# Conv stage of a conv–attention–RNN kernel: decode and means in two column groups of 64 with 256 tokens each, sums of the gated tiles on GpSimd, normalising on 128 partitions

## The chip, the cores and the metric

One core of one Trainium2 chip runs the whole kernel in one launch. The metric is the device time of one execution in microseconds (us); lower is better.

## What is computed

The reference takes `x` of shape (32, 64, 32, 32), group-normalises it, and passes it through a convolution layer, an attention layer and a recurrent layer. The change lies in the first of these. With L = 1024 tokens per image and a model width of 512:

```python
h = einsum('bdl,de->ble', u, W_enc) + b_enc            # 64 channels -> 512
y = causal_conv(h, K of 32 taps) + D * h
y = gelu(y)
g = y @ W_glu + b_glu                                  # 512 -> 1024
g = g[..., :512] * sigmoid(g[..., 512:])
h = layernorm(h + g) * ln_gamma + ln_beta              # over the 512 channels
out = h @ W_dec + b_dec                                # 512 -> 64 channels
```

The rest of the kernel adds `x` to `out`, and goes on with attention and the recurrence over the tokens.

## The kernel before

`prepare` loads the weights, computes the convolution taps and the statistics of the group norm. `conv` (lines 345 to 787) is the convolution layer. Its unit of work is a block of 512 tokens; two images (2048 tokens, four blocks) are a group, so there are 16 groups `g` and 64 blocks `b = 4 g + j`. Channels lie on the partitions: the 512 channels are four tiles `m` of 128 channels by 512 tokens.

Each engine runs its own hand-written order of work, `step(...)`, once per block, driven by `schedule`; the engines meet through semaphores only. `step` on TensorE issues, in this order: the first gated-unit products (24 f16 matmuls), decode of the previous block's tile 3, 12 products of tile 1 (`value`), `squares` of the previous block, 12 products (`gate`), then the Toeplitz matmuls of a block four ahead in four portions (`toeplitz`, 32 small matmuls each) between the decode of tile 0 and the products of tile 2, decode of tile 1, two encode parts around the products of tile 3, and decode of tile 2. A matmul of float32 operands appears in the trace as two records.

How the layer norm and the decode are done together, which is what the change touches:

- `gated_sum` (VectorE, lines 718 to 733) makes the tile `sv` = h + gated product, 128 x 512 float32, in two buffers (`m % 2`).
- `decode` (TensorE, L506 to L510) multiplies `sv` with `w.wc` (128 x 128): columns 0 to 63 are the decode weights with gamma and the mean folded in, columns 64 to 127 all hold 1/512. After the four tiles, the accumulator `D[0]` has the decoded channels on partitions 0 to 63 and the mean of `sv`, once per row, on partitions 64 to 127.
- `square` (ScalarE, L586 to L589) makes `sq` = `sv` squared; GpSimd (L662 to L672) adds the four squares into `qs`, three adds per block; `squares` (TensorE, L512 to L515) multiplies `qs` with a 128 x 128 matrix of 1/512, so that `D[1]` has the mean square on every partition.
- `decoded` (ScalarE, L591 to L596) copies the decoded half to `dec` and writes the square of the mean to `rs`, each 64 x 512. `variance` (VectorE, L735 to L738) subtracts. Once per group `deviation` (ScalarE, L598 to L605) takes Ln and Exp of `rs`, 64 x 2048, and `finish` (VectorE, L740 to L749) multiplies `dec` by `rs` and adds bias and `x` into `xo`, image by image, 64 x 1024.
- SyncE loads `x` a second time into `xo` at `j == 1` (L407 to L413), then issues the copy of encoded tiles `conv_z` (L414 to L422), then the 16 transfers of `stack` (L427 to L438). GpSimd stores `xo` to the tensor `conv_tokens` (L673 to L677), which the next stage reads.

Of the kernel before, what the change touches and what calls it, by code (L numbers as in the profile page):

```python
# [13 lines left out]
P = 128  # L14
# [91 lines left out]
def prepare(nc, i, w, bank, kp_d):  # L106

    with ExitStack() as ctx:
# [12 lines left out]
        with nc.allow_non_contiguous_dma(reason="per-channel vectors, 2 KB each"), nc.Block() as block:  # L121
# [25 lines left out]
            def _(pool):  # L147
# [41 lines left out]
            def _(pe):  # L189
# [8 lines left out]
                for c in range(CH):  # L198
                    mm = pe.matmul(bank[2][:, 0:C], t.onesq[:, :], w.wc[:, c, 0:C], start=(c == 0), stop=(c == CH - 1))
                mm.then_inc(s.cs, 1)  # L200
# [19 lines left out]
            def _(dve):  # L220
# [97 lines left out]

                dve.wait_ge(s.wts_in, 16 * 9)
                link(dve.tensor_scalar(w.enc_hi[:, :], t.wenc[:, :], WSC, None, ALU.mult))  # L320
# [9 lines left out]

                link(dve.memset(w.wc[:, :, C:P], 1.0 / DM))
                for c in range(CH):
                    ins = dve.tensor_scalar(w.wc[:, c, 0:C], t.wdec[:, c, :], t.gam[:, c:c + 1], None, ALU.mult)
                link(dve.tensor_copy(t.wdec2[:, :, 0:C], t.wdec[:, :, :]))
# [3 lines left out]
                for c in range(CH):  # L338
                    dve.tensor_tensor(w.wc[:, c, 0:C], w.wc[:, c, 0:C], t.csum[:, :], ALU.subtract)
                link(dve.tensor_tensor(w.bdec[C:P, :], bank[3][C:P, 0:1], t.bdec0[C:P, :], ALU.add))  # L340

# [7 lines left out]
def conv(nc, i, w, bank, t_d):  # L349


    R, D, G = bank[0:2], bank[2:4], bank[4:8]
    KK = 4
    STEP = 8
    FIRST, LOOPED, LAST = 3, 56, 4 * GN
    with ExitStack() as ctx:
        t = alloc(nc, ctx, "conv", dict(
            xio=([P, GB, L], F32), u=([P, GT], F16), zs=([P, 2, NT, BK], F32), z=([P, NT, NT, BK], F32), zw=([P, COLS], F32), zz=([P, 2, COLS], F32),
            y=([P, NT, BK], F32), hi=([P, NT, NT, BK], F16), lo=([P, NT, NT, BK], F16),
            th=([P, 2, BK], F32), sv=([P, 2, BK], F32), sq=([P, 2, BK], F32), qs=([P, BK], F32), dec=([P, NT, BK], F32),  # L360
            rs=([P, NT, BK], F32)))
        xin, xo = t.xio[0:C, :, :], t.xio[C:P, :, :]
        dec, rs = t.dec[C:P, :, :], t.rs[C:P, :, :]
# [4 lines left out]
        s = sems(nc, ctx, "conv", "xin0 xin1 xo0 xo1 zc0 zc1 st0 st1 u nl z_ps z_sb xt tp_ps gelu yt hi lo glu th gl sv sq pool "  # L368
                                  "stk0 stk1 dec vps dout var ln rstd ml fin passed sp_passed")
# [24 lines left out]
        with nc.Block() as block:  # L394
            @block.sync
            def _(sp):
# [6 lines left out]
                def step(g, j, par, prev, glu, high, nxt, enc, norm):  # L403
# [4 lines left out]
                    if glu and j == 1:  # L408
                        for e in range(GB):
                            reached(sp, stored[e], g * 16)  # L410
# [35 lines left out]
            def _(pe):  # L446
# [115 lines left out]
            def _(act):  # L562
# [23 lines left out]
                def square(b, m):  # L586
                    act.wait_ge(s.sv, b * CH + m + 1)
                    reached(act, s.pool, b * 3 + (-1, 0, 1, 1)[m])
                    act.activation(t.sq[:, m % 2, :], t.sv[:, m % 2, :], ACT.Square).then_inc(s.sq, 1)  # L589

                def decoded(g, b, j):  # L591
                    act.wait_ge(s.dec, (b + 1) * CH)
                    if j == 0:
                        reached(act, s.fin, g * GB)
                    act.activation(dec[:, j, :], D[0][0:C, :], ACT.Copy)
                    act.activation(rs[:, j, :], D[0][C:P, :], ACT.Square).then_inc(s.dout, 1)  # L596

                def deviation(g):  # L598

                    act.preload_act_table_set("natural_log_exp_and_others")  # L600
                    act.wait_ge(s.var, (g + 1) * NT)
                    act.activation(rs, rs, ACT.Ln, bias=w.lneps[C:P, :]).then_inc(s.ln, 1)
# [55 lines left out]
            @block.gpsimd  # L658
            def _(pool):
                def step(g, j, par, prev, glu, high, nxt, enc, norm):  # L660
                    b = g * 4 + j
                    if prev:  # L662
                        pool.wait_ge(s.sq, b * CH)
                        pool.wait_ge(s.pool, (b - 1) * 3 + 2)
                        pool.tensor_tensor(t.qs[:, :], t.qs[:, :], t.sq[:, 1, :], ALU.add).then_inc(s.pool, 1)
                    if glu:
                        pool.wait_ge(s.sq, b * CH + 2)
                        reached(pool, s.vps, b)
                        pool.tensor_tensor(t.qs[:, :], t.sq[:, 0, :], t.sq[:, 1, :], ALU.add).then_inc(s.pool, 1)  # L669
                        pool.wait_ge(s.sq, b * CH + 3)  # L670
                        pool.wait_ge(s.pool, b * 3 + 1)
                        pool.tensor_tensor(t.qs[:, :], t.qs[:, :], t.sq[:, 0, :], ALU.add).then_inc(s.pool, 1)  # L672
                    if prev and j == 0:  # L673
                        for e in range(GB):
                            pool.wait_ge(s.fin, (g - 1) * GB + e + 1)
                            dst = t_d[(g - 1) * GB + e] if isinstance(g, int) else t_d[bass.ds((g - 1) * GB + e, 1)].squeeze(0)
                            pool.dma_start(dst, xo[:, e, :]).then_inc(stored[e], 16)  # L677
                schedule(pool, step)
                for e in range(GB):
                    pool.wait_ge(stored[e], 16 * GN)  # L680

            @block.vector
            def _(dve):
# [36 lines left out]
                def gated_sum(g, b, par, j, m):  # L720
# [8 lines left out]
                    reached(dve, s.dec, b * CH + m - 1)  # L729
                    reached(dve, s.sq, b * CH + m - 1)  # L730
                    if j == 0:
                        dve.wait_ge(z_copied[m % 2], (g * 2 + m // 2 + 1) * 16)
                    dve.tensor_tensor(t.sv[:, m % 2, :], th, cell(t.z, par, m, j), ALU.add).then_inc(s.sv, 1)  # L733

                def variance(b, j):  # L735
                    dve.wait_ge(s.dout, b + 1)
                    dve.wait_ge(s.vps, b + 1)
                    dve.tensor_tensor(rs[:, j, :], D[1][C:P, :], rs[:, j, :], ALU.subtract).then_inc(s.var, 1)  # L738

                def finish(g):  # L740
# [4 lines left out]
                    for e in range(GB):  # L745
                        dve.wait_ge(xo_in[e], (g + 1) * 16)
                        o = xo[:, e, :]
                        dve.scalar_tensor_tensor(out=o, in0=dec[:, 2 * e:2 * e + 2, :].rearrange("p n l -> p (n l)"), scalar=w.bdec[C:P, :],
                                                 in1=o, op0=ALU.add, op1=ALU.add).then_inc(s.fin, 1)  # L749
# [40 lines left out]
def conv_weights(nc, ctx):  # L790

    return alloc(nc, ctx, "cw", dict(
        toep=([P, 2 * CH, Q, Q], F32), enc_hi=([P, DM], F16), enc_lo=([P, DM], F16),
        glu_hi=([P, CH, 2 * DM], F16), glu_lo=([P, CH, 2 * DM], F16), wc=([P, CH, P], F32),
        mean512=([P, P], F32), lneps=([P, 1], F32), benc=([P, CH], F32), bglu=([P, 2 * CH], F32),
        bdec=([P, 1], F32), gscale=([C, B], F32), gshift=([C, B], F32)))
# [1247 lines left out]
```

## Time and profile before

| | |
|---|---|
| median of 3 runs | 4286.66 us (4282.85 to 4289.26) |
| the profiled execution's own time | 4286.8 us |
| its span in the profile | 4285.2 us |
| mean granted TensorE clock | 0.862 of full speed |
| TensorE matmul busy | 3439.2 us (80%) |
| VectorE busy | 2433.5 us (57%) |
| ScalarE busy | 1711.6 us (40%) |
| GpSimd busy | 521.8 us (12%) |

The profile is of one execution. Busy time of a matmul includes its way through the array, so the records of back-to-back matmuls overlap; what one costs in a full stream is the distance of its start to the next start. In the views below, PE is TensorE, PEld its weight loads, DVE is VectorE, ACT is ScalarE, POOL is GpSimd, SP is SyncE. Two numbers such as `128*64 128x512` on a matmul are rows and columns of the weights, and partitions and elements of the moving operand. A form `x64` in the timeline is 64 records of one line run together, with the start of the first.

### The profile page before, as it was taken

The page shows a single profiled execution, that of the slowest core. Times are in us where ns is not written, and L with a number is a line of the kernel's source. Part 1 is how long each engine was busy: PE and PEld are TensorE (multiplying, and loading weights), DVE is VectorE, ACT ScalarE, POOL GpSimd, SP SyncE. Part 2 cuts the span into 40 slices and gives each one's busy share as a digit, 9 for nine tenths or more (in the row PEclk, how much of TensorE's full clock was granted, in tenths as well). Part 3 has the DMA queues.
Part 4 walks back from the last instruction along what each step waited for, and adds up shares of the span by engine and source line. Part 5 has one row for each costly group of instructions (what it writes and reads, how often), then busy time and mean ns, then how long its engine had stood idle before and what let it go on. Part 6 is the DMA issues. An engine that isn't in the chain of part 4 may idle for free. (4 is left out here: it accounts for less than half of the span.)

```text
span 4285.2 us, 106668 instructions
## 1 busy us (share of the span) xinstructions
PE 3439.2 (80%) x42622; PEld 1931.6 (45%) x42622; DVE 2433.5 (57%) x3696; ACT 1711.6 (40%) x3362; POOL 521.8 (12%) x475
## 2 busy tenths in 40 slices
PE   0489999999999999999984655599999986555554
PEld 0244454444544445444431345466666652222222
DVE  7256766666676666766535743388888854211211
ACT  0234444444444444444423300055555544333332
POOL 0001111111111111111112100022222210000000
PEclk9689999999999999999997656699999998555555
DMA  6544444445444444443405100000000000000000
GB/s 124 106 126 112 115 119 113 122 110 126 117 107 126 106 122 116 119 124 99 109 15 117 43 4 5 9 11 10 15 10 10 15 6 0 0 20 20 0 20 20
DMA packets 119704, 285.61 MB, mean 67 GB/s; under 512 B 42795, under 2 KB 51123, under 8 KB 115219
## 3 DMA queue, kind: packets, MB, share of 16 engines
q1 hardware_dynamic: 115923, 269.07, 25.1%
q0 software_dynamic: 3392, 10.89, 1.1%
q8 instruction: 301, 4.93, 0.5%
q14 instruction: 88, 0.72, 0.1%
HBM read 49.02 MB, written 25.37 MB: 17 GB/s over the span
## 5 line engine op out<-in xcount | busy, mean ns | idle before, releaser
L481 PE MATMUL ps<-conv_hi,cw_glu_hi 128*128 128x512 f16 x2048 | 778.1, 380 | 2.2 <-DVE conv_lo L717 2.2
L482 PE MATMUL ps<-conv_lo,cw_glu_hi 128*128 128x512 f16 x2048 | 776.2, 379 | 0.0
L483 PE MATMUL ps<-conv_hi,cw_glu_lo 128*128 128x512 f16 x2048 | 776.2, 379 | 0.0
L1926 PE MATMUL ps<-rn_yx,fw_vw 128*32 128x32 f32 x4096 | 329.6, 252 | 317.6 <-ACT rn_yx L1937 315.4
L1926 PEld LDWEIGHTS ps<-rn_yx,fw_vw 128*32 128x32 f32 x4096 | 192.3, 140 | 455.0 <-ACT rn_yx L1937 452.6
L1937 ACT ACTIVATE rn_yx<-ps 64x32 f32<-64x32 f32 x1024 | 195.6, 191 | 426.3 <-PE ps L1926 426.1
L474 PE MATMUL ps<-conv_zz,cw_toep 64*32 64x64 f32 x16384 | 294.4, 223 | 57.8 <-DMA conv_zz<-conv_zw 43.4
L474 PEld LDWEIGHTS ps<-conv_zz,cw_toep 64*32 64x32 f32 x16384 | 253.9, 110 | 182.9 <-issue 182.9
L713 DVE STREAM_TRANSPOSE conv_y<-conv_zw 128x512 f32<-128x512 f32 x256 | 159.4, 680 | 294.1 <-ACT conv_zw L573 293.4
L481 PEld LDWEIGHTS ps<-conv_hi,cw_glu_hi 128*128 128x128 f16 x2048 | 200.0, 98 | 264.2 <-issue 48.1
L482 PEld LDWEIGHTS ps<-conv_lo,cw_glu_hi 128*128 128x128 f16 x2048 | 200.5, 98 | 261.8 <-issue 64.5
L1945 DVE TENSOR_SCALAR rn_yx<-fw_xn 64x512 f32 (+1 forms) x64 | 37.7, 589 | 484.2 <-PE ps L1926 483.7
L583 ACT ACTIVATE conv_th<-ps,cw_bglu 128x512 f32<-128x512 f32 x256 | 174.9, 683 | 336.6 <-PE ps L483 336.4
L483 PEld LDWEIGHTS ps<-conv_hi,cw_glu_lo 128*128 128x128 f16 x2048 | 200.4, 98 | 241.7
L573 ACT ACTIVATE conv_zw<-ps 128x512 f32<-128x512 f32 x256 | 150.4, 596 | 372.9 <-PE ps L474 301.1
L510 PE MATMUL ps<-conv_sv,cw_wc 128*128 128x512 f32 x512 | 268.0, 605 | 3.5 <-DVE conv_sv L733 3.5
L589 ACT ACTIVATE conv_sq<-conv_sv 128x512 f32<-128x512 f32 x256 | 160.9, 628 | 269.2 <-DVE conv_sv L733 269.2
L724 DVE TENSOR_SCALAR conv_th<-conv_th 128x512 f32<-128x512 f32 x256 | 106.5, 416 | 282.1 <-ACT conv_th L583 282.1
L706 DVE STREAM_TRANSPOSE conv_zw<-conv_zs 128x512 f32<-128x512 f32 x256 | 256.1, 1120 | 0.8 <-DVE conv_y L713 0.7
L717 DVE SCALAR_TENSOR_TENSOR conv_lo<-conv_y,conv_hi 128x512 f16<-128x512 f32 x256 | 228.8, 935 | 44.1 <-ACT conv_hi L578 44.1
L669 POOL TENSOR_TENSOR conv_qs<-conv_sq 128x512 f32<-128x512 f32 x64 | 111.0, 1734 | 1007.0 <-ACT conv_sq L589 1007.0
L1604 POOL TENSOR_TENSOR at_e<-at_e,at_sm 128x512 f32<-128x512 f32 x128 | 133.5, 1048 | 532.1 <-DVE at_sm L1663 532.1
(336 smaller groups left out, 5592.6 us busy)
## 6 DMA issues: line engine op xcount, KB each, us to landing
conv_zz<-conv_zw SPq DMA_DIRECT2D x768, 132.0 KB, 2.4
conv_z<-conv_zs SPq DMA_DIRECT2D x64, 1024.0 KB, 5.0
conv_zz<-conv_zw SPq DMA_DIRECT2D x256, 131.9 KB, 2.4
conv_xio<-in_x_dram SPq DMA_DIRECT2D x64, 256.0 KB, 4.0
prep_xall<-in_x_dram SPq DMA_DIRECT2D x8, 1024.0 KB, 28.8
conv_tokens<-conv_xio POOLq DMA_DIRECT2D x32, 256.0 KB, 2.9
aw_x<-conv_tokens SPq DMA_DIRECT2D x8, 1024.0 KB, 22.3
attn_residual<-tn_res SPq DMA_DIRECT2D x32, 256.0 KB, 3.1
```

The source lines that it names most:

```text
L474: mm = pe.matmul(out, w.toep[C * r:C * r + C, 2 * c + q, ch, :], zz[C * r:C * r + C, q, ch, :, 1:], start=True, stop=True)
L481: pe.matmul(o, w.glu_hi[:, k, col], cell(t.hi, par, k, j), start=(k == 0), stop=False)
L482: pe.matmul(o, w.glu_hi[:, k, col], cell(t.lo, par, k, j), start=False, stop=False)
L483: return pe.matmul(o, w.glu_lo[:, k, col], cell(t.hi, par, k, j), start=False, stop=(k == CH - 1))
L510: pe.matmul(D[0], w.wc[:, m, :], t.sv[:, m % 2, :], start=(m == 0), stop=(m == CH - 1)).then_inc(s.dec, 1)
L583: act.activation(t.th[:, m % 2, :], G[2 * (m % 2) + 1], ACT.Tanh, scale=0.5 / SC, bias=w.bglu[:, CH + m:CH + m + 1]).then_inc(s.th, 1)
L589: act.activation(t.sq[:, m % 2, :], t.sv[:, m % 2, :], ACT.Square).then_inc(s.sq, 1)
L706: dve.transpose(zw[:, :, n // 2, 1 + 16 * (n % 2):17 + 16 * (n % 2)].rearrange("p i k -> p k i"), t.zs[:, c % 2, n, :].rearrange("p (k l) ...
L713: dve.transpose(t.y[:, n, :], zo[:, 16 * n:16 * n + 16, :].rearrange("p k i -> p (k i)")).then_inc(s.yt, 1)
L717: dve.scalar_tensor_tensor(out=cell(t.lo, par, c, n), in0=t.y[:, n, :], scalar=YSC, in1=cell(t.hi, par, c, n), op0=ALU.mult, op1=ALU.subtr ...
L1926: mm = pe.matmul(ps[k:k + Q, n % 8, 0:B], f.vw[:, k:k + Q], t.yx[:, n, :], start=True, stop=True)
L1937: act.activation(t.yx[0:C, (n + 1) % NCH, :], ps[0:C, n % 8, 0:B], ACT.Sigmoid).then_inc(s.y, 1)
```

## The change

`w.wc` shrinks to the 64 decode columns. A decode becomes two matmuls of 64 weight columns and 256 tokens: the first 256 tokens of the block come out on partitions 0 to 63, the others on partitions 64 to 127, of the first 256 columns of `D[0]`. GpSimd also sums the four `sv` tiles (three more adds per block, `qs` has two planes), and `squares` becomes four matmuls of 64 weight columns and 256 tokens: mean in columns 0 to 255 of `D[1]`, mean square in columns 256 to 511. ScalarE squares the mean in a step of its own after that, on 128 x 256. `dec`, `rs` and `xo` hold 128 partitions and half the elements, so the second load of `x` and the store of `xo` are two transfers per image in place of one. `gated_sum` waits in addition for the add that last read its buffer. The bias `b_dec` is loaded to both halves.

```diff
@@ prepare @@
-                pool.dma_start(t.bdec0[C:P, :], i.L0_conv_b_dec.rearrange("(p a) -> p a", a=1)).then_inc(s.wts_in, 16)
+                for h in range(2):
+                    pool.dma_start(t.bdec0[C * h:C * h + C, :], i.L0_conv_b_dec.rearrange("(p a) -> p a", a=1)).then_inc(s.wts_in, 16)
...
-                link(dve.memset(w.wc[:, :, C:P], 1.0 / DM))
...
@@ conv, sync @@
+        def halves(x):
+
+            return x.rearrange("c (n u i) -> c n u i", u=2, i=HK)
...
-                            sp.dma_start(xo[:, e, :], src.rearrange("c h w -> c (h w)")).then_inc(xo_in[e], 16)
+                            src = halves(src.rearrange("c h w -> c (h w)"))
+                            for u in range(2):
+                                sp.dma_start(xo[C * u:C * u + C, e, :].rearrange("p (n i) -> p n i", i=HK), src[:, :, u, :]).then_inc(xo_in[e], 16)
@@ conv, tensor @@
-                    pe.matmul(D[0], w.wc[:, m, :], t.sv[:, m % 2, :], start=(m == 0), stop=(m == CH - 1)).then_inc(s.dec, 1)
+                    for u in range(2):
+                        mm = pe.matmul(D[0][C * u:C * u + C, 0:HK], w.wc[:, m, :], t.sv[:, m % 2, HK * u:HK * u + HK], start=(m == 0), stop=(m == CH - 1))
+                    mm.then_inc(s.dec, 1)
 
                 def squares(b):
-                    pe.wait_ge(s.pool, (b + 1) * 3)
+                    pe.wait_ge(s.pool, (b + 1) * 6)
                     reached(pe, s.var, b)
-                    pe.matmul(D[1], w.mean512[:, :], t.qs[:, :], start=True, stop=True).then_inc(s.vps, 1)
+                    for k in range(2):
+                        for u in range(2):
+                            mm = pe.matmul(D[1][C * u:C * u + C, HK * k:HK * k + HK], w.mean512[:, :], t.qs[:, k, HK * u:HK * u + HK], start=True, stop=True)
+                    mm.then_inc(s.vps, 1)
@@ conv, scalar @@
-                    act.activation(dec[:, j, :], D[0][0:C, :], ACT.Copy)
-                    act.activation(rs[:, j, :], D[0][C:P, :], ACT.Square).then_inc(s.dout, 1)
+                    act.activation(dec[:, j, :], D[0][:, 0:HK], ACT.Copy).then_inc(s.dout, 1)
+
+                def mean_square(b, j):
+                    act.wait_ge(s.vps, b + 1)
+                    act.activation(rs[:, j, :], D[1][:, 0:HK], ACT.Square).then_inc(s.sqm, 1)
...
                     if glu:
                         square(b, 0)
+                    if prev:
+                        mean_square(b - 1, (j - 1) % 4)
@@ conv, gpsimd @@
                     if prev:
+                        pool.wait_ge(s.sv, b * CH)
+                        pool.wait_ge(s.pool, (b - 1) * 6 + 4)
+                        pool.tensor_tensor(t.qs[:, 0, :], t.qs[:, 0, :], t.sv[:, 1, :], ALU.add).then_inc(s.pool, 1)
                         pool.wait_ge(s.sq, b * CH)
-                        pool.wait_ge(s.pool, (b - 1) * 3 + 2)
-                        pool.tensor_tensor(t.qs[:, :], t.qs[:, :], t.sq[:, 1, :], ALU.add).then_inc(s.pool, 1)
+                        pool.tensor_tensor(t.qs[:, 1, :], t.qs[:, 1, :], t.sq[:, 1, :], ALU.add).then_inc(s.pool, 1)
...
-                            pool.dma_start(dst, xo[:, e, :]).then_inc(stored[e], 16)
+                            for u in range(2):
+                                pool.dma_start(halves(dst)[:, :, u, :], xo[C * u:C * u + C, e, :].rearrange("p (n i) -> p n i", i=HK)).then_inc(stored[e], 16)
@@ conv, vector @@
                     reached(dve, s.sq, b * CH + m - 1)
+                    reached(dve, s.pool, (b - 1) * 6 + (3, 5, 7, 7)[m])
...
-                    dve.wait_ge(s.dout, b + 1)
-                    dve.wait_ge(s.vps, b + 1)
-                    dve.tensor_tensor(rs[:, j, :], D[1][C:P, :], rs[:, j, :], ALU.subtract).then_inc(s.var, 1)
+                    dve.wait_ge(s.sqm, b + 1)
+                    dve.tensor_tensor(rs[:, j, :], D[1][:, HK:BK], rs[:, j, :], ALU.subtract).then_inc(s.var, 1)
```

On TensorE, the place between the products of tile 1 and the Toeplitz portions of one block of the loop, before:

```order
L483 MATMUL ps<-conv_hi,cw_glu_lo 128x512
L515 MATMUL ps<-conv_qs,cw_mean 128x512 [waits conv_var,conv_pool]
L481 MATMUL ps<-conv_hi,cw_glu_hi 128x512
...
L474 MATMUL ps<-conv_zz,cw_toep 32x64 x31
L510 MATMUL ps<-conv_sv,cw_wc 128x512 [waits conv_dout,conv_sv]
L474 MATMUL ps<-conv_zz,cw_toep 32x64 [waits conv_z_sb]
```

and after:

```order
L489 MATMUL ps<-conv_hi,cw_glu_lo 128x512
L525 MATMUL ps<-conv_qs,cw_mean 64x256 [waits conv_var,conv_pool]
L525 MATMUL ps<-conv_qs,cw_mean 64x256 x3
L487 MATMUL ps<-conv_hi,cw_glu_hi 128x512
...
L480 MATMUL ps<-conv_zz,cw_toep 32x64 x31
L517 MATMUL ps<-conv_sv,cw_wc 64x256 [waits conv_dout,conv_sv]
L517 MATMUL ps<-conv_sv,cw_wc 64x256
L480 MATMUL ps<-conv_zz,cw_toep 32x64 [waits conv_z_sb]
```

One 128-column matmul becomes two (decode) or four (squares) of 64 columns in the same place of the order; nothing else on TensorE moves.

On GpSimd, the adds of one block of the loop, before:

```order
L665 TENSOR_TENSOR conv_qs<-conv_qs,conv_sq 128x512 [waits conv_pool]
...
L669 TENSOR_TENSOR conv_qs<-conv_sq 128x512 [waits conv_vps,conv_sq]
...
L672 TENSOR_TENSOR conv_qs<-conv_qs,conv_sq 128x512 [waits conv_pool]
```

and after:

```order
L681 TENSOR_TENSOR conv_qs<-conv_qs,conv_sv 128x512 [waits conv_pool]
L683 TENSOR_TENSOR conv_qs<-conv_qs,conv_sq 128x512 [waits conv_sq]
...
L687 TENSOR_TENSOR conv_qs<-conv_sv 128x512 [waits conv_vps,conv_sv]
L689 TENSOR_TENSOR conv_qs<-conv_sq 128x512 [waits conv_sq]
...
L692 TENSOR_TENSOR conv_qs<-conv_qs,conv_sv 128x512 [waits conv_pool]
L694 TENSOR_TENSOR conv_qs<-conv_qs,conv_sq 128x512 [waits conv_sq]
```

Each add of a square has an add of the gated tile directly ahead of it.

## Rows read from the trace of the kernel before

**Rows 1.** The page's first line: the span.

```profile
span 4285.2 us, 106668 instructions
```

**Rows 2.** Windows: us, busy PE, PEld, DVE, ACT, POOL, PEclk, DMA share, GB/s.

```profile
700.00:1100.00 400.00, 399.97 (x4659) 197.42 (x4658) 266.04 (x361) 188.83 (x293) 61.44 (x45) 1.00 0.44 114
```

**Rows 3.** Line L510: duration ns min/median/max, first and last start.

```profile
L510 PEld LDWEIGHTS ps<-conv_sv,cw_wc x512: 186/190/190, 255.8 to 2230.5; 128*128 128x128 f32 x171
```

**Rows 4.** Timeline of PE in one conv block: start us, us, engine, line.

```profile
1203.52 0.38 PE L482 MATMUL ps<-conv_lo,cw_glu_hi 128*128 128x512 f16 x1
1203.74 0.38 PE L483 MATMUL ps<-conv_hi,cw_glu_lo 128*128 128x512 f16 x1
1204.05 1.10 PE L474 MATMUL ps<-conv_zz,cw_toep 64*32 64x64 f32 x64
...
1216.59 1.02 PE L510 MATMUL ps<-conv_sv,cw_wc 128*128 128x512 f32 x2
1217.45 0.38 PE L481 MATMUL ps<-conv_hi,cw_glu_hi 128*128 128x512 f16 x1
...
1226.08 1.02 PE L515 MATMUL ps<-conv_qs,cw_mean 128*128 128x512 f32 x2
...
1230.65 1.13 PE L510 MATMUL ps<-conv_sv,cw_wc 128*128 128x512 f32 x2
1231.71 1.10 PE L474 MATMUL ps<-conv_zz,cw_toep 64*32 64x64 f32 x64
```

**Rows 5.** Timeline of PE in the attention stage, where 64-column float32 matmuls run.

```profile
3093.75 1.02 PE L1381 MATMUL ps<-at_vb,aw_taps 128*128 128x512 f32 x2
3094.70 1.94 PE L1414 MATMUL ps<-at_a1t,at_n 128*64 128x512 f32 x8
3096.47 1.03 PE L1416 MATMUL ps<-at_vc,aw_wout 128*64 128x512 f32 x4
3097.33 1.89 PE L1414 MATMUL ps<-at_a1t,at_n 128*64 128x512 f32 x8
3099.05 1.03 PE L1416 MATMUL ps<-at_vc,aw_wout 128*64 128x512 f32 x4
3100.00 1.09 PE L1390 MATMUL ps<-aw_ident,at_e 128*128 128x128 f32 x8
```

**Rows 6.** Timeline of DVE in the same conv block.

```profile
1219.30 0.69 DVE L733 TENSOR_TENSOR conv_sv<-conv_th,conv_z 128x512 f32<-128x512 f32 x1
1219.91 2.95 DVE L717 SCALAR_TENSOR_TENSOR conv_lo<-conv_y,conv_hi 128x512 f16<-128x512 f32 x3
```

**Rows 7.** Timeline of POOL at the same time.

```profile
1220.82 1.50 POOL L665 TENSOR_TENSOR conv_qs<-conv_qs,conv_sq 128x512 f32<-128x512 f32 x1 [6.04 <-ACT conv_sq L589]
```

**Rows 8.** Line L669, an add of the same size: duration ns min/median/max.

```profile
L669 POOL TENSOR_TENSOR conv_qs<-conv_sq x64: 1262/1265/2712, 262.8 to 2219.0; 128x512 f32<-128x512 f32 x64
```

**Rows 9.** Timeline of SP around the second load of x (step j = 1).

```profile
1292.91 1.23 SPq L413 DMA_DIRECT2D conv_xio<-in_x_dram  x2
1294.76 0.69 SPq L422 DMA_DIRECT2D conv_z<-conv_zs  x1
```

**Rows 10.** Line L422: from issue to landing.

```profile
DMA to landing us min/median/max: 4.4/5.0/7.1
```

**Rows 11.** Timeline of ACT: the encode output of step j = 0, one block earlier.

```profile
1273.11 1.27 ACT L566 ACTIVATE conv_zs<-ps,cw_benc 128x512 f32<-128x512 f32 x2 [0.60 <-PE ps L458]
```

**Rows 12.** Timeline of the end of the conv stage, after the last block.

```profile
2234.12 0.69 DVE L738 TENSOR_TENSOR conv_rs<-ps,conv_rs 64x512 f32<-64x512 f32 x1 [3.75 <-PE ps L515]
2234.85 2.00 ACT L602 ACTIVATE conv_rs<-conv_rs,cw_lneps 64x2048 f32<-64x2048 f32 x1 [0.77 <-DVE conv_rs L738]
...
2238.82 2.29 DVE L743 TENSOR_TENSOR conv_dec<-conv_dec,conv_rs 64x2048 f32<-64x2048 f32 x1 [4.00 <-ACT conv_rs L604]
2241.14 2.49 DVE L748 SCALAR_TENSOR_TENSOR conv_xio<-conv_dec,cw_bdec,conv_xio 64x1024 f32<-64x1024 f32 x2
...
2243.93 0.54 POOL L677 DMA_DIRECT2D conv_tokens<-conv_xio  x1 [0.66 <-DVE conv_xio L748]
```

More of the change, by code:

```diff
@@ L198, in _ @@
                 for c in range(CH):
-                    mm = pe.matmul(bank[2][:, 0:C], t.onesq[:, :], w.wc[:, c, 0:C], start=(c == 0), stop=(c == CH - 1))
+                    mm = pe.matmul(bank[2][:, 0:C], t.onesq[:, :], w.wc[:, c, :], start=(c == 0), stop=(c == CH - 1))
                 mm.then_inc(s.cs, 1)
@@ L338, in _ @@
                 for c in range(CH):
-                    dve.tensor_tensor(w.wc[:, c, 0:C], w.wc[:, c, 0:C], t.csum[:, :], ALU.subtract)
-                link(dve.tensor_tensor(w.bdec[C:P, :], bank[3][C:P, 0:1], t.bdec0[C:P, :], ALU.add))
+                    dve.tensor_tensor(w.wc[:, c, :], w.wc[:, c, :], t.csum[:, :], ALU.subtract)
+                link(dve.tensor_tensor(w.bdec[:, :], bank[3][:, 0:1], t.bdec0[:, :], ALU.add))
 def reached(eng, sem, value):
@@ L353, in conv @@
     KK = 4
+    HK = BK // 2
     STEP = 8
@@ L357, in conv @@
         t = alloc(nc, ctx, "conv", dict(
[L358 removed]
+            xin=([C, GB, L], F32), xo=([P, GB, L // 2], F32), u=([P, GT], F16), zs=([P, 2, NT, BK], F32), z=([P, NT, NT, BK], F32), zw=([P, COLS], F32), zz=([P, 2, COLS], F32),
             y=([P, NT, BK], F32), hi=([P, NT, NT, BK], F16), lo=([P, NT, NT, BK], F16),
[L360 to L363, printed above, removed]
+            th=([P, 2, BK], F32), sv=([P, 2, BK], F32), sq=([P, 2, BK], F32), qs=([P, 2, BK], F32), dec=([P, NT, HK], F32),
+            rs=([P, NT, HK], F32)))
+        xin, xo, dec, rs = t.xin[:, :, :], t.xo[:, :, :], t.dec[:, :, :], t.rs[:, :, :]
         zw = t.zw[:, :].rearrange("p (i e k) -> p i e k", i=Q, e=GB)
@@ L367, in conv @@
         XT = KK + 1
-        s = sems(nc, ctx, "conv", "xin0 xin1 xo0 xo1 zc0 zc1 st0 st1 u nl z_ps z_sb xt tp_ps gelu yt hi lo glu th gl sv sq pool "
+        s = sems(nc, ctx, "conv", "xin0 xin1 xo0 xo1 zc0 zc1 st0 st1 u nl z_ps z_sb xt tp_ps gelu yt hi lo glu th gl sv sq pool sqm "
                                   "stk0 stk1 dec vps dout var ln rstd ml fin passed sp_passed")
@@ L662, in step @@
                     if prev:
+                        pool.wait_ge(s.sv, b * CH)
+                        pool.wait_ge(s.pool, (b - 1) * 6 + 4)
+                        pool.tensor_tensor(t.qs[:, 0, :], t.qs[:, 0, :], t.sv[:, 1, :], ALU.add).then_inc(s.pool, 1)
                         pool.wait_ge(s.sq, b * CH)
-                        pool.wait_ge(s.pool, (b - 1) * 3 + 2)
-                        pool.tensor_tensor(t.qs[:, :], t.qs[:, :], t.sq[:, 1, :], ALU.add).then_inc(s.pool, 1)
+                        pool.tensor_tensor(t.qs[:, 1, :], t.qs[:, 1, :], t.sq[:, 1, :], ALU.add).then_inc(s.pool, 1)
                     if glu:
+                        pool.wait_ge(s.sv, b * CH + 2)
+                        reached(pool, s.vps, b)
+                        pool.tensor_tensor(t.qs[:, 0, :], t.sv[:, 0, :], t.sv[:, 1, :], ALU.add).then_inc(s.pool, 1)
                         pool.wait_ge(s.sq, b * CH + 2)
-                        reached(pool, s.vps, b)
-                        pool.tensor_tensor(t.qs[:, :], t.sq[:, 0, :], t.sq[:, 1, :], ALU.add).then_inc(s.pool, 1)
+                        pool.tensor_tensor(t.qs[:, 1, :], t.sq[:, 0, :], t.sq[:, 1, :], ALU.add).then_inc(s.pool, 1)
+                        pool.wait_ge(s.sv, b * CH + 3)
+                        pool.wait_ge(s.pool, b * 6 + 2)
+                        pool.tensor_tensor(t.qs[:, 0, :], t.qs[:, 0, :], t.sv[:, 0, :], ALU.add).then_inc(s.pool, 1)
                         pool.wait_ge(s.sq, b * CH + 3)
-                        pool.wait_ge(s.pool, b * 3 + 1)
-                        pool.tensor_tensor(t.qs[:, :], t.qs[:, :], t.sq[:, 0, :], ALU.add).then_inc(s.pool, 1)
+                        pool.tensor_tensor(t.qs[:, 1, :], t.qs[:, 1, :], t.sq[:, 0, :], ALU.add).then_inc(s.pool, 1)
                     if prev and j == 0:
@@ L745, in finish @@
                     for e in range(GB):
-                        dve.wait_ge(xo_in[e], (g + 1) * 16)
+                        dve.wait_ge(xo_in[e], (g + 1) * 32)
                         o = xo[:, e, :]
-                        dve.scalar_tensor_tensor(out=o, in0=dec[:, 2 * e:2 * e + 2, :].rearrange("p n l -> p (n l)"), scalar=w.bdec[C:P, :],
+                        dve.scalar_tensor_tensor(out=o, in0=dec[:, 2 * e:2 * e + 2, :].rearrange("p n l -> p (n l)"), scalar=w.bdec[:, :],
                                                  in1=o, op0=ALU.add, op1=ALU.add).then_inc(s.fin, 1)
```

16 lines of the change are left out of this document (8 added, 8 removed).

## The prediction

> **What bounds the kernel now.** I read the share of busy time by slices first, then the windows, then the order of TensorE's work in one block. The span is 4285.2 us [rows 1]; this execution's own time is 4286.8 us, 0.1 us above the median of the three runs, so the sum below is made against 4286.8 and holds for the median as well. In a window of 400 us in the middle of the conv stage TensorE has a matmul in flight for 399.97 us at a granted clock of 1.00, the 2.4 GHz level [rows 2]. VectorE is busy for 266 us of it, ScalarE for 189, GpSimd for 61. So conv is bound by TensorE's stream alone, and every other engine has a third of its time or more to spare. The first and last decode start 1974.7 us apart [rows 3], over 64 blocks 30.9 us each: one microsecond per block is 1.5% of the kernel.
>
> In such a stream the cost of an instruction is the distance to the next start. An f16 matmul costs 0.22 us. A decode, two records, costs 1217.45 - 1216.59 = 0.86 us, `squares` the same by its equal form. Between two Toeplitz portions, where the weights change shape, a decode costs 1231.71 - 1230.65 = 1.06 us. Entering a Toeplitz portion costs 0.31 us in place of 0.22: 0.09 us for the change of shape [rows 4].
>
> **What the change does on TensorE.** The trace has the new form elsewhere: the attention stage runs float32 matmuls of 64 weight columns in pairs, one of each pair in either half of the columns, with different moving data [rows 5]. Eight records (L1414, two pairs) take 3099.05 - 3097.33 = 1.72 us and four (one pair, L1416) 3097.33 - 3096.47 = 0.86. A single 128-column matmul of two records and as many tokens also takes 0.86. So the two halves of a pair run side by side, for the price of one. Three extras show. From the last 128-column matmul into the pairs it takes 3094.70 - 3093.75 = 0.95, so 0.09 to enter. The first eight records take 1.77 where the later eight take 1.72: 0.05 for the first weights, which nothing hides. Leaving takes 3100.00 - 3099.05 = 0.95, so 0.09 again. With 256 tokens in place of 512 a pair streams for 0.43 us. Per block:
>
> - Decodes of tiles 1, 2 and 3 stand between 128-column f16 matmuls. After: 0.09 + 0.05 + 0.43 + 0.09 = 0.66, and up to 0.02 for roundings and the restart of the f16 stream. I take 0.68: 0.18 us saved each, 0.54 together.
> - The decode of tile 0 stands between Toeplitz portions and pays both changes today. After: 0.05 + 0.43 + 0.09 = 0.57, so 1.06 - 0.57 = 0.49; I take 0.48.
> - `squares` is two pairs one after the other: 0.09 + 0.05 + 0.86 + 0.09 = 1.09 and the same 0.02, so 1.11: 0.25 us lost.
>
> The sum is 0.77 us per block. In the last four blocks, which have no Toeplitz portions, decode 0 saves 0.18 and the sum is 0.47. Together 60 x 0.77 + 4 x 0.47 = 48.1 us. The first Toeplitz and encode jobs, ahead of block 0, are not touched.
>
> **The end of the stage** is a chain with nothing beside it [rows 12]. Variance, Ln, Exp, the multiplication and the two additions work on half the elements per partition: Ln and Exp take 2238.82 - 2234.85 = 3.97 us, after it 2.0; the multiplication 2.29, after it 1.15; the two additions 2.49, after it 1.25; variance 0.69, after it 0.4. That is 4.6 us less (halving is a bound from above for a fixed part of each instruction; I take 4.0). Against it: one more add ahead of the last `squares` (1.26 [rows 8], of which the wait for the square hides half, so 0.6), `squares` 0.25, squaring the mean behind it 0.4 (before, it lay beside the wait), one more store issue 0.54. I take the difference as 2.2 us gained, between 0 and 4.
>
> **What lies beside other work and costs nothing.**
>
> - GpSimd: three more adds of 1.26 us each [rows 8], 61 us busy in 400 become some 110. They matter only to who waits for them. `squares` now waits for the sixth add. The last gated tile is ready at 1219.30 + 0.69 = 1219.99 [rows 6]; two adds of 1.50, as the one of that place took [rows 7], end at 1223.0, and `squares` is due at 1226.08 [rows 4], 0.4 sooner after the change. If this cover of 2.7 us goes, TensorE's queue stands behind `squares`: products, Toeplitz, everything. `gated_sum` waits for an add issued almost a block before it.
> - GpSimd against VectorE: three low parts take 2.95 us while the add runs [rows 6], so 0.98 each where a lone two-input add takes 0.69; and one add beside VectorE's `finish` took 2.71 [rows 8]. If every new add held VectorE for its whole 1.26 us, that would be 3.8 us per block, and VectorE is idle for (400 - 266) / 400 x 30.9 = 10.3 us of one. By the idle time it is hidden, and the sum stays; it only makes the third rival below likelier. The Trainium skill, SBUF — State Buffer (section "SBUF: two separate sides"), says that VectorE and GpSimd share one pair of ports, which is held for a whole instruction while the loser "fully blocks". By that rule the 3.8 us would be paid in full; the rows show 0.3 us per low part beside one add, 0.9 for three, less than the 1.26 of a full block.
> - VectorE and ScalarE: `finish`, `deviation`, `variance` and both outputs of a decode halve; hidden, worth nothing except at the end. ScalarE's new step waits for `squares`, queued ahead of the tanh of tile 1, which needs products that TensorE issues after `squares`: 12 x 0.22 = 2.6 us of cover.
> - SyncE: the second load of `x` is four transfers in place of two, 1.2 us more once per group, ahead of the copy of `conv_z`, issued at 1294.76 [rows 9]. It lands after 5.0 us, at most 7.1 [rows 10]. ScalarE's next encode output, which waits for it, is due a block after 1273.11 [rows 11], at about 1304: 1294.8 + 1.2 + 5.0 = 1301.0 is in time, with 3 us left (1 us with the slowest landing).
> - GpSimd's stores: two more issues per group, behind the adds. `prepare`: one small load and one memset more or less.
>
> So 4286.8 - 48.1 - 2.2 = **4236.5 us**, 1.2% less. About 0.2%, 8.6 us, is what a measurement of this kernel can tell from no change.
>
> The unknown is the price of a change of shape, in and out with the first weights: 0.25 us here, paid four times per block. The form in the attention stage is the same (128 rows, 64 columns, float32), so I stay near it: 0.15 us gives 0.4 per block more, so 4211; 0.33 gives 0.32 less, so 4257. The far ends are 0 and twice the value, in the rivals.
>
> **Rivals.**
>
> - *The change of shape is hidden* behind the stream. Each lone decode saves 0.43, decode 0 saves 0.63, `squares` loses nothing: 60 x 1.92 + 4 x 1.72 + 2.2 = 124.3, so 4162. Against it: 0.09 in front of every Toeplitz portion, and the same at both ends of the pairs [rows 4, 5].
> - *Weights of a second pass are not hidden.* At 0.05 us for each later record pair that has to load weights, seven per block (four in the decodes, three in `squares`), 0.35 x 64 = 22 us come back: 4259. Against it: the pairs follow each other at 0.43 us with a weight load in each [rows 5]. The Trainium skill, TensorE: Matmul & The Clock Gate (Part 3, on packing small matmuls), says that weight loads overlap matmuls in flight only if their row groups differ; both halves here use all 128 rows, so by that rule this rival would be the case, and the rows speak against the rule.
> - *`squares` waits for GpSimd.* Each add has to take more than (1225.7 - 1220.0) / 2 = 2.85 us for it; the slowest seen took 2.71 [rows 8]. At 3.1 each TensorE waits 0.5 us per block: 4268. From 3.25 on it is slower than before.
> - *The pairs run one half after the other* at 256 tokens, the rival on the other side. A lone decode would cost 0.25 + 0.86, 0.25 more than now; decode 0 would cost 1.00, 0.06 less; `squares` 1.97, 1.11 more: 1.8 us per block, so 4286.8 + 115 - 2 = 4400. It is slower than before as soon as a pair takes 0.43 + 0.77 / 6 = 0.56 us. Against it: four records in 0.86 us [rows 5]. Twice the price of a shape change, 0.50 us, takes 1.00 us per block more than the sum has, and would land at 4236.5 + 64 = 4300, and is counted here.
>
> **How the numbers follow.** Forecast 0.74; shape change hidden 0.06; weights not hidden 0.06; waiting for GpSimd 0.08, two of it slower; serial pairs or twice the price 0.06. The range of 4208 to 4262 holds the first and the third, and leaves out the rest. Faster by over 0.2%: 0.74 + 0.06 + 0.06 + 0.05 = 0.91. Within: 0.02. Slower: 0.07.
>
> **What would show it.** Right: the start of a lone decode to the next f16 matmul at 0.58 to 0.60 us, with 0.31 in front of it; two records of a pair at the same start; `squares` at 1.02; the first and last decode about 1927 us apart; TensorE still without a gap in conv; the adds at 1.3 to 1.5 us. Wrong: a releaser from GpSimd in front of `squares`, from VectorE in front of a decode, from the copy of `conv_z` in front of ScalarE's encode output, or pairs whose starts lie 0.2 us apart.

## The result

The changed kernel takes 4246.9 us (median of 4 runs, 4241.5 to 4251.1) where the kernel before takes 4288.0 beside it: 41 us less, a ratio of 0.9906 with a 95% interval of 0.9889 to 0.9923. The forecast was 4236.5. The profiled execution of the changed kernel, 4251.1 us, is the slowest of its four; it is 35.7 us below the profiled one of before, and the sums below are made between these two.

### The profile page after: what moved, and what is told of

Read it like the earlier page. It is cut to its first block and busy times, and to the rows that moved or that the text cites. A ratio compares the mean times of both kernels' runs of the same rounds, so it can differ in the third digit from the quotient of the medians.

```text
span 4249.4 us, 108998 instructions
## 1 busy us (share of the span) xinstructions
PE 3405.4 (80%) x43518; PEld 1882.1 (44%) x43518; DVE 2466.3 (58%) x3695; ACT 1649.5 (39%) x3362; POOL 812.9 (19%) x700
## 5 line engine op out<-in xcount | busy, mean ns | idle before, releaser
L740 DVE SCALAR_TENSOR_TENSOR conv_lo<-conv_y,conv_hi 128x512 f16<-128x512 f32 x256 | 293.4, 1187 | 29.9 <-ACT conv_hi L589 29.5
L687 POOL TENSOR_TENSOR conv_qs<-conv_sv 128x512 f32<-128x512 f32 x64 | 98.5, 1540 | 853.0 <-DVE conv_sv L757 853.0
L757 DVE TENSOR_TENSOR conv_sv<-conv_th,conv_z 128x512 f32<-128x512 f32 x256 | 177.4, 693 | 42.2 <-DVE conv_th L749 28.4
```

The costliest lines, as they stand in the source:

```text
L740: dve.scalar_tensor_tensor(out=cell(t.lo, par, c, n), in0=t.y[:, n, :], scalar=YSC, in1=cell(t.hi, par, c, n), op0=ALU.mult, op1=ALU.subtr ...
```

## The profile after

First the span, and two windows of 1600 us inside the conv stage, the kernel before and then the changed kernel. Columns: window, length, busy time (and instructions) of PE, PEld, DVE, ACT, POOL, then PEclk, DMA share, GB/s.

```profile
span 4249.4 us, 108998 instructions
```

```profile
450.00:2050.00 1600.00, 1599.97 (x18865) 791.04 (x18864) 1068.80 (x1443) 759.46 (x1174) 243.30 (x179) 1.00 0.45 117
```

```profile
450.00:2050.00 1600.00, 1596.18 (x19899) 761.82 (x19898) 1118.81 (x1469) 721.62 (x1195) 485.97 (x364) 1.00 0.45 119
```

TensorE still bounds the stage, at full clock. GpSimd's time has doubled, as three more adds per block make it, and nobody waits for it. But TensorE, which stood still for 0.03 us in 1600 before, now stands still for 3.8. That is new, and no term of the sum holds it.

TensorE around a lone decode, around `squares`, and between two Toeplitz portions (timeline of the changed kernel; start us, length us, line); the rows that answer to [rows 4]:

```profile
1205.02 0.38 PE L489 MATMUL ps<-conv_hi,cw_glu_lo 128*128 128x512 f16 x1
1205.33 0.65 PE L517 MATMUL ps<-conv_sv,cw_wc 128*64 128x256 f32 x4
1205.92 0.39 PE L487 MATMUL ps<-conv_hi,cw_glu_hi 128*128 128x512 f16 x1
...
1208.30 0.38 PE L489 MATMUL ps<-conv_hi,cw_glu_lo 128*128 128x512 f16 x1
1208.61 1.08 PE L525 MATMUL ps<-conv_qs,cw_mean 128*64 128x256 f32 x8
1209.63 0.39 PE L487 MATMUL ps<-conv_hi,cw_glu_hi 128*128 128x512 f16 x1
...
1213.36 0.65 PE L517 MATMUL ps<-conv_sv,cw_wc 128*64 128x256 f32 x4
1213.94 1.10 PE L480 MATMUL ps<-conv_zz,cw_toep 64*32 64x64 f32 x64
```

A lone decode takes 0.31 to enter and 0.59 to the next f16 matmul; without the 0.22 of the f16 matmul ahead that is 0.68, as forecast. `squares` takes 1.33 - 0.22 = 1.11, as forecast. Decode 0 takes 0.58 where it took 1.06.

The first and last decode (line L517; the answer to [rows 3]):

```profile
L517 PEld LDWEIGHTS ps<-conv_sv,cw_wc x1024: 132/134/136, 257.2 to 2192.7; 128*64 128x64 f32 x171
```

They are 1935.5 us apart, against 1974.7: 39.2 us less, where the forecast had 48.1. Where the rest of the difference stands, in the profiled pair: the first decode is 1.4 us later, the end of the stage, from the last decode to the first instruction of the next stage, 1.4 longer, and what follows 0.6 longer. -39.2 + 1.4 + 1.4 + 0.6 = -35.8, the difference of the spans.

Most of the standstill is in the Toeplitz portions. This is one of them in the changed kernel:

```profile
724.04 0.38 PE L489 MATMUL ps<-conv_hi,cw_glu_lo 128*128 128x512 f16 x1
724.35 0.52 PE L480 MATMUL ps<-conv_zz,cw_toep 64*32 64x64 f32 x18
725.34 0.87 PE L480 MATMUL ps<-conv_zz,cw_toep 64*32 64x64 f32 x45 [0.47 <-issue]
```

A portion is 64 records in 1.04 us, 16 ns each. Here it stops after record 18, where the program has no wait; "issue" says that the engine waited for nothing that the profile shows. By the starts of the records in the trace, 12 of 207 portions between 450 and 2050 us lose 5.9 us in this way and five decodes 1.3 us more; before it was one portion, with 0.3. (The whole stage has 240 portions; 13 of them lose 6.4 us.) Below, such a place is called a stop, and the time lost there a gap.

## The experiments

Each was timed in up to five rounds beside the kernel before on the same chip; its ratio is to that. The first four kernels of the table shared one chip, the last three another.

| kernel | median us | before us | ratio (95% interval) | TensorE standing still, 450 to 2050 us |
|---|---|---|---|---|
| after_again | 4253.8 | 4293.1 | 0.9910 (0.9895 to 0.9926) | 7.2 |
| d3_by_squares | 4228.2 | 4293.1 | 0.9844 (0.9831 to 0.9858) | 1.3 |
| d3_d1_merged | 4228.7 | 4293.1 | 0.9843 (0.9830 to 0.9857) | 2.5 |
| no_sv_adds | 4262.6 | 4293.1 | 0.9927 (0.9914 to 0.9941) | 9.9 |
| squares_alone | 4307.4 | 4290.0 | 1.0039 (1.0025 to 1.0052) | 0.2 |
| squares_split | 4277.0 | 4290.0 | 0.9964 (0.9950 to 0.9977) | 11.1 |
| z_copy_quarter | 4245.4 | 4290.0 | 0.9894 (0.9879 to 0.9909) | 0.7 |

The last column is 1600 us less TensorE's busy time in that window. It counts of each gap only what lies beyond the last matmul's way through the array, some 0.2 us, so gaps are longer than it says.

### The changed kernel again

No edit.

> The changed kernel as it is, on the chip of the other three, as their baseline: about 4247. If the gaps inside Toeplitz portions (13 of 220 portions, 6.5 us in the first trace, with no semaphore in them) are tied to the place in the code, they come back at the same places, with 5 to 8 us; if they were chance, at others or not at all.

Measured: 4253.8 us, 39 us below before. Most gaps came back at the same places. The portion at 724 us of the first trace stops here too, again after record 18 (line, start and length in us):

```profile
722.85 0.52 PE L480 MATMUL ps<-conv_zz,cw_toep 64*32 64x64 f32 x18
724.39 0.82 PE L480 MATMUL ps<-conv_zz,cw_toep 64*32 64x64 f32 x43 [1.02 <-issue]
```

In all, record starts show 8.8 us lost in 14 portions and 2.2 in six decodes. The loop of the program is eight blocks long, and most places are after record 28 in one block of the eight, 18 in the next, 6 and 63 in the one after. What stops TensorE is tied to a place in its program, its length varies, and no operand or semaphore is late, so it may be the instructions themselves that come late there.

The trace can test that. The kernel's program is read by DMA too: the page's queue q8, kind "instruction", has packets of 16 KB, some three per block, and the trace has the start of each. In the changed kernel 11 of the 12 portions that stop go on 2.3 to 2.6 us after such a packet began, and in this run all 14 go on 2.2 to 2.6 us after one began; windows that wide behind every packet cover about a twentieth of the time. So the gaps are late instructions.

### One change of shape less

```diff
                     if glu:
                         first_unit(g, b, par, j)
-                    if prev:
-                        decode(b - 1, 3)
                     if glu:
                         value(b, par, j, 1)
                     if prev:
+                        decode(b - 1, 3)
                         squares(b - 1)
```

> The changed kernel with one edit: the decode of tile 3 is issued right ahead of squares, in the same shape, in place of 12 products earlier. Theory (a change of shape costs TensorE 0.09 us in, 0.05 for the first weights, 0.09 out and 0.01 on the next f16 matmul): one round trip less per block, 0.25 us x 64 = 16 us below the changed kernel, so about 4231; the pair group D, S takes 0.31 to enter and about 1.45 us to the next f16 matmul, where alone they take 0.58 and 1.02 with an entry each. Rival (the price seen around a lone pair is mostly its own streaming, not the change of shape): 0 to 5 us.

Measured: 4228.2 us, 25.7 below the changed kernel, beyond the 16 of the theory. Timeline of this kernel around the group:

```profile
1197.00 0.38 PE L489 MATMUL ps<-conv_hi,cw_glu_lo 128*128 128x512 f16 x1
1197.31 0.65 PE L517 MATMUL ps<-conv_sv,cw_wc 128*64 128x256 f32 x4
1197.79 1.03 PE L525 MATMUL ps<-conv_qs,cw_mean 128*64 128x256 f32 x8
1198.75 0.39 PE L487 MATMUL ps<-conv_hi,cw_glu_hi 128*128 128x512 f16 x1
```

Decode and `squares` take 1.75 - 0.22 = 1.53 us together, where apart they take 0.68 + 1.11 = 1.79: 0.26 saved per block, 16.6 us in 64. The rest, about 9 us, is not in this place; gaps fell from 7.2 to 1.3 us of standstill, by record starts in the portions from 8.8 to 1.8, which is most of it. The rival is out.

### And another half of one

```diff
                     if glu:
-                        gate(b, par, j, 2, (2, 3))
                         decode(b, 1)
+                        gate(b, par, j, 2, (2, 3))
```

> The edit of d3_by_squares, and the decode of tile 1 directly behind the last Toeplitz portion in place of six products later. Theory: one exit and one entry become one change of shape, 0.10 us x 60 = 6 us more, so 22 us below the changed kernel, about 4225. Rival as before: 0 to 5 us below it; and if the gated tile of a decode comes too late, a wait on VectorE's sv in front of the decode.

Measured: 4228.7 us, no gain over d3_by_squares that its interval can show. The first and last decode are 5.7 us closer together by the records (1909.2 against 1914.9), as expected, but in the profiled run the first one came 1.8 us later. Whether the 6 us are there is left open. Between 450 and 2050 us no decode waited, and gaps in the portions are down to 0.1 us, but Toeplitz matmuls now wait three times for ScalarE, which has to empty their accumulator first:

```profile
PE ps L480 <- ACT conv_zw L583: 1.6, 3, 0.7
```

The columns are the us of waiting in total, the number of waits and the longest.

### One change of shape more

```diff
                     if prev:
-                        squares(b - 1)
+                        squares(b - 1, (0,))
                     if glu:
-                        gate(b, par, j, 1)
+                        gate(b, par, j, 1, (0, 1))
+                    if prev:
+                        squares(b - 1, (1,))
+                    if glu:
+                        gate(b, par, j, 1, (2, 3))
```

> The changed kernel with one change of shape more: the two pairs of squares are no longer side by side, six f16 products of tile 1 stand between them. Theory: one more round trip of 0.25 us per block, 16 us above the changed kernel, whose ratio to before was 0.991: 0.995. Rival (only a first change of shape counts, or other work hides it): 0.991 to 0.992.

Measured: 0.9964, above the 0.995 of the theory and clear of the rival. One of the two pairs in the timeline of this kernel:

```profile
1186.26 0.38 PE L489 MATMUL ps<-conv_hi,cw_glu_lo 128*128 128x512 f16 x1
1186.57 0.65 PE L526 MATMUL ps<-conv_qs,cw_mean 128*64 128x256 f32 x4
1187.15 0.39 PE L487 MATMUL ps<-conv_hi,cw_glu_hi 128*128 128x512 f16 x1
```

Two such pairs are 2 x 0.67 = 1.34, 0.23 above the 1.11 of the four together (0.25 unrounded), 16 us in 64 blocks. Against the changed kernel on its own chip it lost 0.9964 - 0.9910 = 0.0054, 23 us; gaps grew as well, to 11.1 us of standstill, by record starts to 19.2 us in 36 portions.

### The `squares` edit alone on the kernel before

```diff
-                    pe.matmul(D[1], w.mean512[:, :], t.qs[:, :], start=True, stop=True).then_inc(s.vps, 1)
+                    for k in range(2):
+                        for u in range(2):
+                            mm = pe.matmul(D[1][C * u:C * u + C, BK // 2 * k:BK // 2 * k + BK // 2], w.mean512[:, 0:C], t.qs[:, BK // 2 * k:BK // 2 * k + BK // 2], start=True, stop=True)
+                    mm.then_inc(s.vps, 1)
```

> The kernel before, with nothing changed but squares: four matmuls of 64 columns and 256 tokens over the one plane of qs, so that TensorE's part of that edit runs alone (the variance then holds other tokens than it should; the same number of instructions reads it). Theory: 0.26 us per block more for the shape change and first weights, so 17 us above the kernel before on this chip, ratio 1.004. Rival (the price belongs to the decodes or to GpSimd): ratio 1.000 to 1.001.

Measured: 4307.4 against 4290.0, 17.3 us more, ratio 1.0039 (1.0025 to 1.0052). The term of the sum is confirmed by itself: that part of the change is a loss, paid for the decodes' gain.

### The change without its adds

The edit takes out the three adds of `sv` and the waits for them; `squares` reads the sum of squares for both planes, and the mean is squared with a scale of 0, so the variance lacks the mean. The main lines:

```diff
-                        pool.tensor_tensor(t.qs[:, 0, :], t.qs[:, 0, :], t.sv[:, 1, :], ALU.add).then_inc(s.pool, 1)
...
-                        pool.tensor_tensor(t.qs[:, 0, :], t.sv[:, 0, :], t.sv[:, 1, :], ALU.add).then_inc(s.pool, 1)
...
-                        pool.tensor_tensor(t.qs[:, 0, :], t.qs[:, 0, :], t.sv[:, 0, :], ALU.add).then_inc(s.pool, 1)
...
-                    reached(dve, s.pool, (b - 1) * 6 + (3, 5, 7, 7)[m])
```

> The changed kernel without GpSimd's three adds of the gated tiles; both halves of squares read the sum of squares, and the square of the mean is taken with a scale of 0, so the variance lacks the mean: same instructions elsewhere. Theory (the adds lie beside other work): within 4 us of the changed kernel, with TensorE's gaps inside the Toeplitz portions unchanged; 0.6 to 1.2 us less only at the end of the stage. Rival (the adds hold VectorE or squares and cost what the forecast lacks): 8 to 12 us below the changed kernel.

Measured: 4262.6 us, 8.7 above the changed kernel; neither the theory nor the rival had that. The window of this kernel:

```profile
450.00:2050.00 1600.00, 1590.06 (x19698) 758.29 (x19686) 1043.90 (x1465) 721.88 (x1189) 241.38 (x207) 1.00 0.45 118
```

and its portion at the place known from the changed kernel:

```profile
724.04 0.52 PE L480 MATMUL ps<-conv_zz,cw_toep 64*32 64x64 f32 x18
724.96 0.87 PE L480 MATMUL ps<-conv_zz,cw_toep 64*32 64x64 f32 x46 [0.40 <-issue]
```

VectorE is busy for 1043.9 us instead of 1118.8: the adds cost it 75 us in 1600, 1.4 us per block, all hidden. So the forecast's zero for them stands, and the rival is out with its sign. TensorE's program is the same as in the changed kernel and each instruction costs the same, but 30 portions lose 15.5 us here, against 12 and 14 portions with 5.9 and 8.8. The same places in the program, more often and longer: when an instruction comes late depends on what the others do at that time.

### A lighter copy of `conv_z`

The copy is 1 MB, the largest transfer of the stage. It is in flight, for 6.1 us in the median after the change and 5.0 before [rows 10], around the portions that stop. The copy now moves a quarter, so three quarters of the `h` in `h + g` are the constant 0.5:

```diff
-                        sp.dma_start(dst, t.zs[:, c % 2, :, :]).then_inc(z_copied[c % 2], 16)
+                        sp.dma_start(dst[:, 0:1, :], t.zs[:, c % 2, 0:1, :]).then_inc(z_copied[c % 2], 16)
...
+                pool.memset(t.z[:, :, :, :], 0.5).then_inc(s.zinit, 1)
```

> The changed kernel with the copy of conv_z cut to a quarter of its bytes (conv_z is filled with 0.5 once at the start, so three quarters of the residual are wrong). Same instructions on TensorE. Theory on the gaps inside Toeplitz portions (they stand at fixed places of TensorE's program, so the instructions come late, and they come late because the 1 MB copy takes the DMA engines at that time): the gaps go, 11 us of excess become under 2, and the time is 5 to 10 us below the changed kernel, ratio 0.988 to 0.990. Rival (the instruction supply is late by itself, from the denser stream): the same gaps at the same places, ratio 0.991.

Measured: the window, and the portion at the same place:

```profile
450.00:2050.00 1600.00, 1599.33 (x20012) 763.63 (x20001) 1120.57 (x1472) 722.54 (x1198) 487.28 (x364) 1.00 0.38 94
```

```profile
723.63 1.10 PE L481 MATMUL ps<-conv_zz,cw_toep 64*32 64x64 f32 x64
```

Of the gaps in the portions 1.2 us in five portions are left: three after record 62, two short ones (0.14 and 0.19 us) at the known place after record 18. Five decodes still lose 0.9 us, against 1.3 and 2.2. TensorE's program is unchanged, so the denser stream alone does not make the gaps of the portions; with the full copy they are 5.9 and 8.8 us, with a quarter 1.2. In time it is 0.9894 (0.9879 to 0.9909), 0.0016 below the changed kernel's ratio, about 7 us and within the interval of either: it is the trace that tells theory and rival apart, and not the time.

The packets of q8 show how. The known place comes once in eight blocks, 5.4 to 5.7 us after the copy's issue, and record 19 is due 0.3 us later. The passes from 718 to 1965 us, six in each kernel:

| kernel | start of the program's packet, us after the issue of the copy | stops |
|---|---|---|
| changed kernel | 1.7, 2.2, 4.0, 4.1, 4.3, 4.5 | the last four |
| changed kernel again | 3.4, 4.1, 4.6, 4.7, 4.7, 4.8 | the last five |
| d3_by_squares | 2.1, 2.6, 2.7, 2.9, 3.4, 3.5 | the last two, 0.3 us each |
| no_sv_adds | 4.0, 4.1, 4.6, 4.7, 5.0, 5.1 | all six |
| z_copy_quarter | 2.0, 2.1, 2.9, 3.2, 3.6, 3.7 | the last two, under 0.2 us |

In all 19 stops record 19 follows 2.3 to 2.5 us after the packet's start. Where the packet starts early enough, TensorE does not stop, whatever the size of the copy; with the quarter copy none of the six starts later than 3.7 us.

## Why the prediction held, and where it missed

- **TensorE as the bound, and the pairs side by side.** Held. Six pairs per block run at the price of one half each; the rival of serial pairs and the one of weights that are not hidden are out (1.02 us from the start of `squares` to the next f16 matmul leaves room for one exposed load of 0.05, not for four).
- **The price of a change of shape.** Held: 0.25 per round trip forecast, 0.26 measured by taking one away, 0.25 by adding one, both at the place of the edit; 17.3 us by `squares` alone, 0.27 per block. The whole times moved by more, 26 and 23 us, since gaps went and came with the edits.
- **The sum per block.** 0.77 forecast. By the unrounded starts of the records a lone decode saves 0.169, decode 0 saves 0.473, `squares` loses 0.262: 0.72. Four terms read to 0.01 and each taken a little too well cost 3 us over the stage.
- **"TensorE still without a gap in conv."** Missed, and it is the largest part: 39.2 us measured between first and last decode, 60 x 0.72 + 4 x 0.41 = 44.8 by the terms; 5.6 us are gone by difference, and the places where instructions come late lose 6.9 us more than before between 450 and 2050 us, so the two accounts agree to 1.3 us. The kernel before ran the same portions with 0.3 us of it, so its trace gave no price. The forecast looked for waits on semaphores and on queues and had no term for the supply of instructions.
- **The end of the stage.** Missed in size and sign: 2.2 us gained forecast, 1.4 lost. The chain up to the last addition did shrink, from 13.1 to 11.2 us after the last decode's start, 1.9 us where the forecast's terms for it (4.0 - 0.6 - 0.25 - 0.4) make 2.75, with the parts near their halves:

```profile
2197.24 0.38 ACT L610 ACTIVATE conv_rs<-ps 128x256 f32<-128x256 f32 x1 [3.50 <-PE ps L525]
2197.64 1.28 ACT L614 ACT_TABLE_LOAD   x1
2197.66 0.42 DVE L761 TENSOR_TENSOR conv_rs<-ps,conv_rs 128x256 f32<-128x256 f32 x1 [5.05 <-ACT conv_rs L610]
2198.94 1.15 ACT L616 ACTIVATE conv_rs<-conv_rs,cw_lneps 128x1024 f32<-128x1024 f32 x1
2200.12 1.06 ACT L618 ACTIVATE conv_rs<-conv_rs 128x1024 f32<-128x1024 f32 x1
...
2201.21 1.23 DVE L766 TENSOR_TENSOR conv_dec<-conv_dec,conv_rs 128x1024 f32<-128x1024 f32 x1 [3.12 <-ACT conv_rs L618]
2202.47 1.42 DVE L771 SCALAR_TENSOR_TENSOR conv_xo<-conv_dec,cw_bdec,conv_xo 128x512 f32<-128x512 f32 x2
2203.52 2.36 POOL L700 DMA_DIRECT2D conv_tokens<-conv_xo  x4 [8.35 <-DVE conv_xo L771]
...
2213.58 0.48 SPq L857 DMA_DIRECT2D ap_w<-in_L_attn_w_qkv_dram  x1
```

  One part of it stood in no term: ScalarE loads a table (ACT_TABLE_LOAD, 1.28 us) between the squaring of the mean and Ln. The variance is ready at 2198.08, but Ln starts at 2198.94, when the load is over, 0.9 us later. Before, the load ended at 2234.08, ahead of the variance, and cost nothing. That load and the first instruction of the next stage, before:

```profile
2232.80 1.28 ACT L600 ACT_TABLE_LOAD   x1
2249.97 0.47 SPq L834 DMA_DIRECT2D ap_w<-in_L_attn_w_qkv_dram  x1
```

  From the last addition to the next stage it now takes 2213.58 - 2203.89 = 9.7 us, before 2249.97 - 2243.63 = 6.3: 3.4 us more, where the forecast had 0.54 for "one more store issue". Four stores are issued where two were, so the last one is issued 1.2 us after the addition, before 0.3; it lands at most 2.7 us after its issue, before 2.9. The other 2.7 us, as near as these figures go, lie between the last landing and the next stage. What they are is left open; no kernel tried it.
- **GpSimd.** Held in its cost, zero: `squares` never waited for it between 450 and 2050 us. But the forecast's reading of the rows was wrong. It took 2.95 us for three low parts as 0.98 each, 0.3 more beside an add [rows 6]. The single records say otherwise: two take 0.68, and the third, which starts while an add runs, takes 1.75. After the change two of the three start during an add. The low part before and after (duration ns min/median/max), then three of them and the adds in the timeline after:

```profile
L717 DVE SCALAR_TENSOR_TENSOR conv_lo<-conv_y,conv_hi x256: 660/685/1761, 170.9 to 2129.9; 128x512 f16<-128x512 f32 x128
L740 DVE SCALAR_TENSOR_TENSOR conv_lo<-conv_y,conv_hi x256: 658/693/1762, 172.2 to 2097.0; 128x512 f16<-128x512 f32 x128
...
1202.69 4.04 DVE L740 SCALAR_TENSOR_TENSOR conv_lo<-conv_y,conv_hi 128x512 f16<-128x512 f32 x3
1202.93 1.57 POOL L681 TENSOR_TENSOR conv_qs<-conv_qs,conv_sv 128x512 f32<-128x512 f32 x1 [4.61 <-DVE conv_sv L757]
1204.46 1.72 POOL L683 TENSOR_TENSOR conv_qs<-conv_qs,conv_sq 128x512 f32<-128x512 f32 x1
```

  In the whole stage 60 low parts took some 1.76 us before and 120 after the change, 60 again in no_sv_adds; every one of them started during an add and ended some 0.55 us behind it. One more of them per block is 1.07 of the 1.4 us that the adds cost VectorE; the additions of `finish` have 0.25 more. The gated sum kept its 0.69. The Trainium skill, SBUF — State Buffer (section "SBUF: two separate sides"), says that of a VectorE instruction with two SBUF inputs and a GpSimd one the second is fully blocked. The trace agrees where the two meet, with 1.76 us in place of 0.69, and not with the forecast's objection to the rule. What kept the sum at a third of the 4.4 us of the three new adds is that most of their time lies beside idle time of VectorE or beside instructions that are not blocked, such as the transposes at 1.12 us each with and without the adds.
- **SyncE.** Between 400 and 2100 us the second load of `x` cost no wait on ScalarE's encode output, as forecast; ahead of that ScalarE waited twice for the copy, 2.4 us in all, before the change once, 0.8. But the copy of `conv_z` behind it, which the forecast followed only to its reader, is what most of the gaps in the portions hang on.

All misses of the profiled pair point the same way: 3.3 us in the sum per block, 5.6 in gaps, 3.6 at the end of the stage, 1.4 before the first decode and 0.6 behind the stage make the 14.5 us between the 50.3 forecast and the 35.8 measured. No error covered another; the range of 4208 to 4262 held them all, but not because the gaps had been thought of.

What is not settled is what makes a packet of the program start late. That it waits behind the copy's own packets in the DMA engines is likely, since it starts earlier when the copy is cut, but only argued: d3_by_squares and two passes of the changed kernel have early packets with the full copy. That the DMA engines were almost idle at the moment of a gap fits, as the packet is over by then (947 ns long, from 691.68 us, for the gap at 693.5). The gaps in the decodes, which stayed with the quarter copy, were not followed up.

## What to carry to other kernels

Split a matmul into column halves where its neighbours are split too: a lone pair gave back 0.25 us of the 0.43 it saved, one between portions that change shape anyway gave back nothing, and grouping a decode with `squares` was worth 0.6% of the kernel in one move of a line (4228.2 us, the lowest time here), two thirds of it by the shape and one third by fewer gaps. In a stream without slack, count how many instructions it takes in per microsecond, and look which large transfer is in flight when the rate is highest; a gap without a releaser that returns at the same record of the same loop body points to late instructions, not to a late operand, and the starts of the packets of the program's queue can confirm it. Do not read the cost of a collision from the mean of merged records: one of three was blocked in full and two not at all. And follow a chain at the end of a stage to the first instruction of the next one: halving its arithmetic saved 1.9 us, and from the last addition on, with twice the number of stores, it took 3.4 longer.

## What the runs showed of the hardware

Two 64-column float32 matmuls with 256 different tokens each ran in 0.43 us, half of what a 128-column one takes for 512 tokens (0.86); entering that form from 128-column matmuls cost 0.09 us, leaving it 0.09, the first weights 0.05. Small matmuls that follow each other every 16 ns stood still for up to 1.3 us (no_sv_adds) at fixed places of the program, and went on some 2.4 us after the start of a 16 KB packet of the program's queue; with a 1 MB copy nearby these gaps were 5.9 and 8.8 us in 1600, with a quarter of it 1.2. A VectorE instruction with two SBUF inputs that started during a GpSimd add took 1.76 us in place of 0.69; three such adds per block cost VectorE 1.4 us, measured by taking them away.
